# State scans of a selective-scan layer read their decays from three PSUM banks, tile by tile

**Profile.** The page is one execution under the profiler, slowest core; times in us unless marked ns, Lnnn a source line. Parts: engine busy times, 40 slices in busy tenths (PEclk is TensorE's granted clock), DMA queues, the critical chain, the costliest instruction groups (busy, mean ns, idle before and its releaser), DMA issues.

```text
span 505.4 us, 6166 instructions; the slowest of 8 cores (496.1 to 505.4 us)
## 1 busy us (share of the span) xinstructions
PE 395.5 (78%) x2236; PEld 326.1 (65%) x2236; DVE 385.4 (76%) x466; ACT 255.2 (51%) x398; POOL 269.3 (53%) x159
## 2 busy tenths in 40 slices
PE   5785457464844489888898898988988979779997
PEld 2235345343532357777787797987987769669996
DVE  2989999999999984645767968878778764954443
ACT  3466435353544424445647657757766665243330
POOL 1747545353535711788656656686786423706540
PEclk9877777889695579999999989999999989968888
DMA  8958000000000006464216262123230003333301
GB/s 214 311 185 224 2 0 0 0 1 0 1 0 0 0 7 181 132 183 166 64 42 170 68 202 67 61 62 84 64 141 27 0 1 126 125 126 125 126 1 42
DMA packets 9103, 42.08 MB, mean 83 GB/s; under 512 B 976, under 2 KB 1104, under 8 KB 7408
## 3 DMA queue, kind: packets, MB, share of 16 engines
q1 hardware_dynamic: 9072, 41.68, 26.7%
HBM read 41.12 MB, written 0.56 MB: 82 GB/s over the span
## 4 chain that ended last, share of the span: by engine, by line
DVE 42%; PE 32%; issue 9%; POOL 7%; ACT 6%; DMA 2%; SPq 1%; DVEq 0%; ACTq 0%; POOLq 0%
DVE state L1058 18%; PE bank L374 11%; PE bank L1687 8%; POOL f_w L518 3%; PE bank L1461 3%; ACT f_w L648 3%; POOL f_raw L512 2%; DMA f_raw<-ffn_w 2%; DVE c_kms L1114 2%; DVE c_max L1186 2%; DVE c_pT L1128 2%; DVE c_kss L1110 2%; PE bank L1497 2%; PE bank L1546 2%; DVE drive L1036 1%
## 5 line engine op out<-in xcount | busy, mean ns | idle before, releaser
L1058 DVE TENSOR_TENSOR_SCAN state<-decay,drive 128x2048 f32<-128x2048 f32 x16 | 106.9, 6682 | 0.1
L556 POOL TENSOR_TENSOR drive<-du,Brow 128x1536 f32<-128x1536 f32 (+1 forms) x16 | 59.0, 3691 | 65.1 <-DVE state L1058 63.3
L1461 PE MATMUL bank<-ident,state 128*128 128x128 f32 x128 | 26.5, 374 | 60.7 <-DVE state L1058 60.7
L1461 PEld LDWEIGHTS bank<-ident,state 128*128 128x128 f32 x128 | 20.8, 191 | 71.3 <-DVE state L1058 71.3
L728 ACT ACTIVATE decay<-delta,aneg 128x511 f32<-128x511 f32 x64 | 41.1, 711 | 46.1 <-DVE state L1058 44.6
L596 POOL TENSOR_TENSOR e_w<-e_raw,e_w 128x2048 fp32r<-128x2048 f32 (+1 forms) x9 | 40.8, 4532 | 36.0 <-ACT e_w L859 36.0
L1687 PEld LDWEIGHTS bank<-e_xT,e_w 128*128 128x128 f32 x384 | 51.3, 211 | 0.9 <-issue 0.2
L1687 PE MATMUL bank<-e_xT,e_w 128*128 128x256 f32 x384 | 51.7, 299 | 0.0
L402 POOL TENSOR_TENSOR c_w<-c_raw,c_w 128x1024 fp32r<-128x1024 f32 (+1 forms) x24 | 48.7, 2031 | 0.0
L591 POOL TENSOR_SCALAR c_p<-c_p,c_rsum 128x512 f32<-128x512 f32 x32 | 22.9, 729 | 31.6 <-DVE c_rsum L1198 31.6
L1497 PE MATMUL bank<-f_xT,f_w 128*128 128x256 f32 x264 | 34.1, 286 | 6.2 <-POOL f_w L518 6.2
(11 more groups left out here) (189 smaller groups left out, 939.0 us busy)
## 6 DMA issues: line engine op xcount, KB each, us to landing
e_raw<-expert_w SPq DMA_DIRECT2D x8, 1536.0 KB, 8.2
f_raw<-ffn_w SPq DMA_DIRECT2D x11, 768.0 KB, 5.0
c_raw<-attn_w SPq DMA_DIRECT2D x16, 512.0 KB, 3.7
Brow<-B_rows SPq DMA_DIRECT2D x4, 1024.0 KB, 9.7
c_raw<-attn_w SPq DMA_DIRECT2D x8, 256.0 KB, 3.2
v_w_first<-value_w SPq DMA_DIRECT2D x1, 1536.0 KB, 17.6
state<-x_gate SPq DMA_DIRECT2D x1, 1024.0 KB, 10.6
ctxT<-ctxT SPq DMA_DIRECT2D x2, 256.0 KB, 3.6
```

The source lines that it names most:

```text
L556: nc.gpsimd.tensor_tensor(drive[:, n % 2, 0:tiles], du[:, 0:tiles, :], bc(Brow[:, n, :].unsqueeze(1), [P, tiles, S]), ALU.mult).then_inc(a ...
L1058: nc.vector.tensor_tensor_scan(state[:, n % 2].rearrange("p t s -> p (t s)"), decay[:, n % 2].rearrange("p t s -> p (t s)"), drive[:, n % ...
L1461: i = nc.tensor.transpose(bank[2 * (n % 2) + j][:, t * P:(t + 1) * P], state[:, n % 2, t, T + j * P:T + (j + 1) * P], ident[:, :])
```

**Old kernel.**

| what | us |
|---|---|
| median of 3 runs | 509.03 (507.45 to 509.37) |
| span of the profiled execution, slowest core | 505.4 |
| spans of the 8 cores | 496.1 to 505.4 |
| VectorE busy | 385.4 (76%) |
| TensorE busy | 395.5 (78%) |
| GpSimd busy | 269.3 (53%) |
| ScalarE busy | 255.2 (51%) |
| of VectorE: 16 scans | 106.9, mean 6.68 |
| share of the scans in the chain that ended last | 18% |

**Computes.**

```python
xc = jax.lax.conv_general_dilated(xp, conv_w[:, None, :], ...)
u = jax.nn.silu(xc + conv_b[None, :, None])
x_dbl = jnp.einsum('ke,bel->bkl', x_proj_w, u)
...
Bm = x_dbl[:, DR:DR + DS]
Cm = x_dbl[:, DR + DS:]
delta = jax.nn.softplus(jnp.einsum('er,brl->bel', dt_proj_w, dt_lo) + dt_proj_b[None, :, None])
A = -jnp.exp(A_log)
def step(state, xs):
    d_t, B_t, C_t, u_t = xs
    dA = jnp.exp(d_t[..., None] * A)
    state = state * dA + (d_t * u_t)[..., None] * B_t[:, None, :]
    y_t = jnp.einsum('ben,bn->be', state, C_t)
    return (state, y_t)
...
y = y + D[None, :, None] * u
y = y * jax.nn.silu(z)
```

**Modification.** The two SBUF buffers of decays go. ScalarE writes each tile's decay for each state into one of three PSUM banks in turn, and VectorE scans tile by tile (64 scans of 512 elements instead of 16 of 2048), with one semaphore count for each. GpSimd computes the drive of all four tiles in two instructions of two tiles for states 1 to 15; VectorE computes that of state 0, one tile at a time. The transposed states have one pair of banks (6 and 7) instead of two pairs, the sum stays in bank 4, and the values for the cross attention use banks 5 and 3, all within the loop. The accumulation of a state into `y` on VectorE lies behind the second scan of the next state. The weighing on ScalarE lies behind the third decay of the next state. Parts left out of the diff: the zeroing of the first decays, the waits of the values for banks 6 and 7, and where TensorE waits for the last value.

```diff
 PE_CONV = 3
 PROJECTED = (0, 1, 3, 2)
 CONVOLVED = (0, 1, 3, 2)
-def pool_tiles(n):
-
-    return 3 if n else 2
-
-
+DECAY_BANKS = 3
+TURN_BANK = 6
+SUM_BANK = 4
 FFN_ORDER = (1, 0)
 B_CHUNK = 4
 WEIGHTS = {"K": (WK, WQ), "Q": (WQ, WO), "O": (WO, WCOLS)}
 WV = CK * HW
 V_FIRST = 6
-V_EARLY = 3
-V_LATE = 2 * NP - 2
-V_BANKS = (5, 2, 3), (7, 5, 6), (6, 7)
+V_EARLY = 2
+V_BANKS = 5, 3
 def value_bank(i):
-    if i < V_EARLY:
-        return V_BANKS[0][i]
-    return V_BANKS[1][(i - V_EARLY) % len(V_BANKS[1])] if i < V_LATE else V_BANKS[2][i - V_LATE]
+    return V_BANKS[i % len(V_BANKS)]
...
                                     ).then_inc(a_delta_pool, 1)
-            for n in range(NS):
-                if n < 2:
-
-                    pool.wait_ge(a_du, pool_tiles(n))
+            pool.wait_ge(a_drive_dve, ET)
+            for n in range(1, NS):
                 pool.wait_ge(a_B[n // B_CHUNK], 16)
-                need(pool, a_scan, n - 1)
-                tiles = pool_tiles(n)
-                nc.gpsimd.tensor_tensor(drive[:, n % 2, 0:tiles], du[:, 0:tiles, :],
-                                        bc(Brow[:, n, :].unsqueeze(1), [P, tiles, S]), ALU.mult
-                                        ).then_inc(a_drive_pool, 1)
+                for half in range(2):
+                    two = slice(2 * half, 2 * half + 2)
+                    need(pool, a_scan, (n - 2) * ET + 2 * half + 2 if n >= 2 else 0)
+                    nc.gpsimd.tensor_tensor(drive[:, n % 2, two], du[:, two, :],
+                                            bc(Brow[:, n, :].unsqueeze(1), [P, 2, S]), ALU.mult
+                                            ).then_inc(a_drive_pool, 1)
             for t in range(F_RAW, F_SPLIT):
                 ffn_scaled(t)
...
             for j in range(TT):
                 act.wait_ge(a_zT, j + 1)
                 nc.scalar.activation(zgate[:, j, :], bank[6 + j][:, :], ACT.Copy).then_inc(a_zgate, 1)
+            def decayed(n, t):
+
+                at = n * ET + t
+                if n == 0:
+                    delta_ready(act, t)
+                need(act, a_scan, at - DECAY_BANKS + 1)
+                nc.scalar.activation(bank[at % DECAY_BANKS][:, :], delta[:, t, :], ACT.Exp,
+                                     scale=aneg[:, t * NS + n:t * NS + n + 1]).then_inc(a_decay, 1)
+
             def weigh_state(n):
                 act.wait_ge(a_turn, (n + 1) * TT + 1)
                 need(act, a_ysum, n)
-                nc.scalar.activation(ysc[:, (n + 1) % 2, :], bank[2 * (n % 2)][:, :], ACT.Copy,
+                nc.scalar.activation(ysc[:, (n + 1) % 2, :], bank[TURN_BANK][:, :], ACT.Copy,
                                      scale=xdT[:, 0, DR + NS + n:DR + NS + n + 1]).then_inc(a_ysc, 1)
             def value_out(i):
...
             act.wait_ge(a_neg, 1)
             act.wait_ge(a_xdT, 1)
             for n in range(NS):
-                need(act, a_scan, n - 1)
                 for t in range(ET):
-                    if n == 0:
-                        delta_ready(act, t)
-                    e = nc.scalar.activation(decay[:, n % 2, t, 1:], delta[:, t, 1:], ACT.Exp,
-                                             scale=aneg[:, t * NS + n:t * NS + n + 1])
-                e.then_inc(a_decay, 1)
-                if n == 0:
-
-                    act.wait_ge(a_turn, 1)
-                    nc.scalar.activation(ysc[:, 0, :], bank[6][:, :], ACT.Copy).then_inc(a_ysc, 1)
-                if n >= 2:
-                    weigh_state(n - 2)
-                for i in range(V_EARLY) if n == 1 else [n - 2 + V_EARLY] if 0 <= n - 2 < V_LATE - V_EARLY else []:
-                    value_out(i)
+                    decayed(n, t)
+                    if n == 0 and t == 2:
+
+                        act.wait_ge(a_turn, 1)
+                        nc.scalar.activation(ysc[:, 0, :], bank[TURN_BANK][:, :], ACT.Copy).then_inc(a_ysc, 1)
+                    if n == 1 and t < V_EARLY:
+                        value_out(t)
+                    if n >= V_EARLY and t == 0:
+                        value_out(n)
+                    if n and t == 2:
+                        weigh_state(n - 1)
             nc.scalar.preload_act_table_set("silu_and_others")
             act.wait_ge(a_zgate, TT)
             nc.scalar.activation(zgate[:, :, :], zgate[:, :, :], ACT.Silu).then_inc(a_zsilu, 1)
-            for n in (NS - 2, NS - 1):
-                weigh_state(n)
+            weigh_state(NS - 1)
             ffn_hi(2)
-            for i in range(V_LATE, 2 * NP):
-                value_out(i)
             def norm_hi(n, xT, i, o):
...
                 split_rest(nc.vector, t)
-            def drive_rest(n):
-                dve.wait_ge(a_B[n // B_CHUNK], 16)
-                tiles = pool_tiles(n)
-                nc.vector.tensor_tensor(drive[:, n % 2, tiles:], du[:, tiles:, :],
-                                        bc(Brow[:, n, :].unsqueeze(1), [P, ET - tiles, S]), ALU.mult
-                                        ).then_inc(a_drive_dve, 1)
+            def first_drive(t):
+                dve.wait_ge(a_du, t + 1)
+                dve.wait_ge(a_B[0], 16)
+                nc.vector.tensor_tensor(drive[:, 0, t], du[:, t, :], Brow[:, 0, :], ALU.mult).then_inc(a_drive_dve, 1)
+
+            def scan(n, t):
+
+                at = n * ET + t
+                dve.wait_ge(a_decay, at + 1)
+                dve.wait_ge(*((a_drive_pool, 2 * (n - 1) + t // 2 + 1) if n else (a_drive_dve, t + 1)))
+                nc.vector.tensor_tensor_scan(state[:, n % 2, t], bank[at % DECAY_BANKS][:, :], drive[:, n % 2, t], 0.0,
+                                             ALU.mult, ALU.add).then_inc(a_scan, 1)
             def add_state(n):
                 dve.wait_ge(a_turn, (n + 2) * TT)
                 dve.wait_ge(a_y, n + 1)
-                nc.vector.scalar_tensor_tensor(y[:, :], bank[2 * (n % 2) + 1][:, :],
+                nc.vector.scalar_tensor_tensor(y[:, :], bank[TURN_BANK + 1][:, :],
                                                xdT[:, 1, DR + NS + n:DR + NS + n + 1], y[:, :],
                                                ALU.mult, ALU.add).then_inc(a_y, 1)
-            dve.wait_ge(a_du, ET)
-            drive_rest(0)
+            first_drive(0)
+            first_drive(1)
             dve.wait_ge(a_xdT, 1)
             dve.wait_ge(a_zT, TT)
             for n in range(NS):
-                dve.wait_ge(a_decay, n + 1)
-                dve.wait_ge(a_drive_pool, n + 1)
-                dve.wait_ge(a_drive_dve, n + 1)
                 need(dve, a_turn, n * TT if n >= 2 else 0)
-                nc.vector.tensor_tensor_scan(state[:, n % 2].rearrange("p t s -> p (t s)"),
-                                             decay[:, n % 2].rearrange("p t s -> p (t s)"),
-                                             drive[:, n % 2].rearrange("p t s -> p (t s)"),
-                                             0.0, ALU.mult, ALU.add).then_inc(a_scan, 1)
-                if n + 1 < NS:
-                    drive_rest(n + 1)
+                for t in range(ET):
+                    scan(n, t)
+                    if n == 0 and t < 2:
+                        first_drive(t + 2)
+                    if n and t == 1:
+                        add_state(n - 1)
                 if n == 0:
                     dve.wait_ge(a_turn, TT)
-                    nc.vector.tensor_copy(y[:, :], bank[7][:, :]).then_inc(a_y, 1)
-                else:
-                    add_state(n - 1)
+                    nc.vector.tensor_copy(y[:, :], bank[TURN_BANK + 1][:, :]).then_inc(a_y, 1)
             add_state(NS - 1)
             dve.wait_ge(a_zsilu, 1)
             dve.wait_ge(x_loaded, 16)
...
             def sum_state(n):
                 pe.wait_ge(a_ysc, n + 2)
-                nc.tensor.matmul(bank[4][:, :], ident[:, :], ysc[:, (n + 1) % 2, :], start=(n < 0), stop=(n == NS - 1)
+                nc.tensor.matmul(bank[SUM_BANK][:, :], ident[:, :], ysc[:, (n + 1) % 2, :], start=(n < 0), stop=(n == NS - 1)
                                  ).then_inc(a_ysum, 1)
-            for i in range(1, V_EARLY - 1):
+            for i in range(1, V_EARLY):
                 half_values(i)
             sum_state(-1)
-            half_values(V_EARLY - 1)
             for n in range(NS):
-                if n == NS - 1:
-                    sum_state(n - 2)
-                pe.wait_ge(a_scan, n + 1)
-                if n == 1:
-
-                    pe.wait_ge(a_v, V_EARLY)
+                pe.wait_ge(a_scan, (n + 1) * ET)
                 for j in range(TT):
-                    if n >= 2:
-                        pe.wait_ge(a_y if j else a_ysc, n)
+                    pe.wait_ge(a_y if j else a_ysc, n + 1)
                     for t in range(ET):
-                        i = nc.tensor.transpose(bank[2 * (n % 2) + j][:, t * P:(t + 1) * P],
+                        i = nc.tensor.transpose(bank[TURN_BANK + j][:, t * P:(t + 1) * P],
```

(23 more changed lines are left out.)

**Effect.** Run time went down by 9.3%.

The changed kernel takes 460.74 us (median of 5 runs, 459.67 to 466.96), the kernel before beside it 509.02 us. The ratio is 0.9071, 95% interval 0.9049 to 0.9094: 47 us less. One run of the changed kernel (466.96 us) and one of the experiment with one tile of the drive back on VectorE (478.76 us) stand in the medians but not in the ratios, since one die ran at a lower clock in them.

What follows compares the result with a forecast made beforehand. VectorE was taken to bound the kernel through its chain of scans. The scans were to end some 42.5 us earlier, with 1.5 us left for the stages behind: 509.0 - 41 = 468 us, range 461 to 480.

Steps and rivals of the forecast that it cites:

- contention over SBUF reads: Loop over the states: scans beside GpSimd lose 2.6 us as both engines read two SBUF operands; a decay in PSUM removes this.
- a state of 5.5 us: Loop after the change: each state takes 5.5 us, from VectorE's 5.3 us, GpSimd's 5.0 us and imperfect hand-offs; before, 8.07 us.
- VectorE's share was put at 5.3 us: Per state after the change: four scans of 1.17 us each and one accumulation of about 0.66 us, no drive.
- hand-offs that do not quite fit: Loop after the change: allowance for waits between engines, taking a state from VectorE's 5.3 us to 5.5 us.
- GpSimd was put at 5.0 us: Whole drive of one state on GpSimd, scaled as 2048 x 3.74/1536 = 5.0 us, nearly as much as VectorE's 5.3 us.
- The start: Before the loop: products and drive need about 0.6 us per tile without GpSimd beside them; first scan starts near 50.7 us.
- State 0: First state, with its two interleaved drives: ends near 56.6 us; fifteen more states then end near 139 us.
- the reserve of 1.5 us: Behind the scans: stages untouched, with 1.5 us left for a longer tail or a changed TensorE clock.
- The rival: Loop: scans from PSUM still lose 3.5 us to GpSimd, a state 8.8 us, kernel near 516 us; slower by over 0.5%: 0.03.

**Why the prediction was right.**

The forecast was 468 us, range 461 to 480. The direction and the mechanism held. The median of 460.74 us lies just below the range's end; the ratio applied to the time of before (0.9071 x 509.02 = 461.7 us) lies just within it. So the forecast was 6.3 us too high, by a mis-sized term, and the outcome only just met the range.

**The main cause, contention over SBUF reads, is shown.** From the start of the first scan to the end of the last the kernel before took 125.4 us and the changed one 83.1 us: 42.3 of the 46.4 us between the profiled spans. In the middle of the loop a state fell from 8.17 to 5.12 us. Of these 3.05 us, 2.4 are the scans, which no longer wait for GpSimd (6.92 us from the start of a scan to the next instruction before, 4 x 1.12 = 4.48 after), and 0.6 are VectorE's share of the drive, which GpSimd took over. A scan that read decay and drive from SBUF took 7.00 us when it met a multiplication of GpSimd, and 4.41 us alone. With a decay in PSUM four tile scans take 4.55 us with GpSimd working under nearly all of the loop. Moving only the decays of the changed kernel back to SBUF raised a state from 5.12 to 9.03 us and the kernel to 1.031 times the time of before, from 0.907 times. With the decays in SBUF and the whole drive on VectorE, so that GpSimd was idle, a tile scan took 1.21 us again, so the memory alone is not slow. The Trainium skill, SBUF — State Buffer, section "Who interferes with whom", says that a VectorE instruction with two SBUF inputs contends with a GpSimd instruction that reads SBUF, that the ports they share are an exclusive lock, and that the order of issue decides which of the two is blocked. This case's trace agrees in both orders: a scan that found GpSimd at work ended 4.28 us after GpSimd, which is its own 4.41 us less 0.13; and, with the decays of the changed kernel back in SBUF, a multiplication of 2.35 us that found a scan at work took 3.18.

**The term that was mis-sized: a state of 5.5 us, measured 5.12.** VectorE's share was put at 5.3 us (four scans of 1.17 us and 0.66 us); the scans follow each other every 1.12 us and the accumulation into `y` takes 0.64 us from start to start, so it is 4.48 + 0.64 = 5.12 us. The first and last scan of the kernel before, divided by four, gave 1.105 us, and the issue time put on top of it was 0.06 us where the runs show 0.01. The other 0.2 us were for hand-offs that do not quite fit, because GpSimd was put at 5.0 us. It needs 4.67. The estimate scaled a multiplication of 3.74 us for three tiles, but that one had started at 109.84 us, while VectorE was still at its own multiplication (0.66 us from 109.62 us) with two SBUF operands. It held a wait, about 0.3 us: GpSimd's two-tile instruction takes 2.33 us and its four-tile one 4.53 us, so three tiles are 3.43 us. With 0.45 us of room VectorE does not wait: it sat idle for 0.0 us before its scans, and they keep their 1.19 us. Fifteen states x 0.38 us = 5.7 us, nearly all of the miss of 6.3 us.

**The start held, seen from where it begins.** The products and the first drives were to take 0.6 us per tile without GpSimd beside them, from 4.06 and 4.34 us. They took 1.88 us for three tiles and 1.28 us for two. The first scan came at 51.98 and not 50.7 us, since the stage in front, which the change does not touch, ended 1.3 us later on this core (first product at 46.69 and not 45.40 us). Over the eight cores it starts between 44.83 and 47.09 us before and between 44.94 and 46.69 us after, so this is scatter. State 0 ended at 57.73 us instead of 56.6.

**The stretch behind the scans grew, as the reserve of 1.5 us allowed for.** From the last scan to the first product of the feed-forward layer it took 12.9 us and not 11.1. The chain of waits after shows TensorE's part of it:

```profile
135.14 1.97 PE bank L1445 x8
137.11 3.43 PE bank L1432 x4
...
145.27 1.97 PE bank L353 x8
147.24 1.71 PE bank L1456 x2
```

These four took 1.79, 2.72, 1.08 and 0.86 us before. The granted clock of this stretch is 0.63 of full speed after and 0.84 before; the eight transposes of a state take 1.09 us in the loop after, where the granted clock is 0.97, and 1.97 us here, the lower level of 1.2 GHz for a good part of the stretch. TensorE had done nothing for 3.16 us when the last state arrived (2.13 before). That alone does not settle it: with the decays of the changed kernel back in SBUF TensorE was idle for 3.16 us at this place too, and its eight transposes took 1.09 us, as in the loop. Why the clock was lower here stays open. The later stages then took 311.0 us instead of 312.6, so the two terms nearly cancel. In the profiled executions: 46.6 us less until the end of the last scan, 1.8 more behind it, 1.6 less in the rest, 46.4 in all.

**The rival was a scan from PSUM that contends as before, with 516 us.** It fell: GpSimd's instructions lie under the scans for 4.67 us of each 5.1, and the scans keep their 1.19 us. With the decays of the changed kernel back in SBUF the kernel did lose as the rival says, a state of 9.03 us where it has 8.8. That loss was sized at 2.6 us for 3.74 us of multiplying, thus 3.5 us for the whole drive. That ratio is wrong in kind. The scan loses the time in which both are under way, all of it: 7.00 - 4.41 = 2.59 us of the 2.72 us for which the two overlapped. With the whole drive on GpSimd in the kernel before, the scan lost 8.39 - 4.41 = 3.98 us, and 3.45 had been expected.

**What the single parts are worth.** The whole drive on GpSimd alone makes the kernel before 2.0% slower (1.0195). With scans by tile, their hand-offs and the new places in PSUM added, and decays still in SBUF, it is 3.1% slower (1.0308). The decays in PSUM then take it to 9.3% faster. With the decays in PSUM and one tile of the drive still on VectorE it is 6.7% faster (0.9332). The move of the drive and the place of the decays are not gains that add up: the second turns the first from a loss into a gain, since GpSimd's work no longer stands in VectorE's way.

**What to carry to other kernels.**

Where one instruction on an otherwise even engine has two durations, look at what the other engines do beside the long ones before calling it slow: a wait for a memory interface is booked as busy time, so a fully busy engine may still be waiting, as VectorE was here for 2.6 of each 8.17 us. Where a VectorE instruction with two operands runs beside GpSimd work that reads SBUF, try one operand in PSUM, if ScalarE or TensorE writes it anyway and there are banks to spare; here the help from GpSimd was worth having only once that held (0.6 us less for each state with it, 0.8 us more without). When the cost of such work is read from a row, take it from one that did not itself wait.

**What the runs showed of the hardware.**

- A VectorE instruction with two SBUF operands and a GpSimd instruction that reads SBUF did not run together, and went by whole instructions. A scan caught behind GpSimd ends its own 4.41 us, less 0.13 us, after GpSimd does: 4.28 us with a multiplication of 3.74 us and 4.28 us with one of 4.53 us. A scan of one tile, 1.21 us alone, ended 1.08 us after GpSimd: the same 0.13 us less.
- It works in both directions. Caught behind a scan of 1.2 us, a multiplication of 2.35 us took 3.18 us; one caught behind a VectorE multiplication of 0.67 us took 1.63 us for one tile, where 1.2 us is the estimate from the two durations in the last point. A long wait of this kind is in the kernel before: GpSimd's scaling of the feed-forward weights was ready while a scan held on, and took 5.39 us instead of the 1.28 us that it takes in the changed kernel. These are the two rows, the kernel before first:

```profile
170.72 5.39 POOL L512 TENSOR_TENSOR f_raw<-f_raw,ds_gain 128x512 f32<-128x512 f32 x1
```

```profile
127.24 1.28 POOL L504 TENSOR_TENSOR f_raw<-f_raw,ds_gain 128x512 f32<-128x512 f32 x1
```

- A scan of 512 fp32 elements takes 1.21 us with both operands in SBUF and 1.19 us on the average with one in PSUM, and one of 2048 takes 4.41 us: cutting it in four costs 0.14 us, as four take 4.55 us from the first to the last.
- GpSimd multiplies 1024 elements in 2.33 us (instructions that follow each other without a gap) and 2048 in 4.53 us, which is 2.15 ns for each further element.
